# One 80-row product that spreads C, and an earlier collection of a state's sums, in two state-space stages

**Profiler page.** How to read it: one execution, slowest core, us unless ns; L and a number is a source line. 1 busy time by engine, 2 the same in 40 slices (tenths; PEclk the granted TensorE clock), 3 DMA queues, 4 the chain that set the end, 5 groups by cost and what they waited for, 6 DMA issues and landing times. The chain is left out here.

```text
span 4857.7 us, 67789 instructions
## 1 busy us (share of the span) xinstructions
PE 4011.3 (83%) x20144; PEld 2192.2 (45%) x20144; DVE 3603.6 (74%) x11339; ACT 2026.1 (42%) x4275; POOL 1682.9 (35%) x1642
## 2 busy tenths in 40 slices
PE   7999766999886788878878878754899979997799
PEld 4555322555552365655655656532233323332344
DVE  5777534787434699999999999954798958998211
ACT  2444322343223344444444444432566645664332
POOL 2222000332000144444444444410777747775000
PEclk9999767898567777777878878766899989999899
DMA  2000000000000000000000000000222212221000
GB/s 85 2 2 2 1 0 0 2 2 2 0 0 5 0 1 1 1 1 1 1 1 1 1 1 1 1 0 0 64 70 70 70 35 70 70 68 44 0 6 11
DMA packets 42631, 84.31 MB, mean 17 GB/s; under 512 B 4561, under 2 KB 8657, under 8 KB 42065
## 3 DMA queue, kind: packets, MB, share of 16 engines
q1 hardware_dynamic: 42032, 73.81, 4.9%
q10 hardware_dynamic: 288, 6.73, 0.3%
HBM read 77.90 MB, written 2.62 MB: 17 GB/s over the span
## 5 line engine op out<-in xcount | busy, mean ns | idle before, releaser
L1009 PE MATMUL bank<-a2kT,a2qx 128*128 128x32 f32 (+37 forms) x1024 | 513.0, 654 | 289.5 <-ACT a2ex L1159 289.5
L1280 POOL TENSOR_TENSOR a2ex<-a2ex,a2rest 128x512 f32<-128x512 f32 (+5 forms) x264 | 322.2, 1248 | 805.6 <-ACT a2rest L1170 805.6
L1136 DVE MATCH_REPLACE8 a2rest<-a2top,a2rest 128x40 f32<-128x40 f32 (+49 forms) x1440 | 600.1, 425 | 0.0
L1132 DVE MAX8 a2top<-a2rest 128x8 f32<-128x40 f32 (+49 forms) x1440 | 520.1, 425 | 0.0
L1033 PE MATMUL bank<-a2v,a2et 128*128 128x129 f32 (+10 forms) x2560 | 417.9, 298 | 25.2 <-ACT a2et L1181 25.2
L1009 PEld LDWEIGHTS bank<-a2kT,a2qx 128*128 128x128 f32 x1024 | 245.2, 297 | 422.7 <-issue 306.6
L1181 ACT ACTIVATE a2et<-bank 128x512 f32<-128x512 f32 (+2 forms) x344 | 186.8, 567 | 531.3 <-PE bank L1026 531.0
L1033 PEld LDWEIGHTS bank<-a2v,a2et 128*128 128x128 f32 (+10 forms) x2560 | 337.5, 193 | 101.3 <-ACT a2et L1181 47.5
L1968 POOL TENSOR_TENSOR mbbu<-mbdtu,mbbs 128x1024 f32<-128x1024 f32 x128 | 299.8, 2356 | 128.2 <-DVE mbhs L2004 103.8
L1968 POOL TENSOR_TENSOR mfbu<-mfdtu,mfbs 128x1024 f32<-128x1024 f32 x128 | 299.4, 2353 | 125.7 <-DVE mfhs L2004 104.1
L2004 DVE TENSOR_TENSOR_SCAN mbhs<-bank,mbbu 128x512 f32<-128x512 f32 x256 | 298.2, 1206 | 34.8 <-POOL mbbu L1968 34.8
(11 more groups left out here) (504 smaller groups left out, 8826.4 us busy)
## 6 DMA issues: line engine op xcount, KB each, us to landing
mfbs<-mfb_rows SPq DMA_DIRECT2D x128, 256.0 KB, 3.2
mbbs<-mbb_rows SPq DMA_DIRECT2D x128, 256.0 KB, 3.2
wts<-w_dram ACTq DMA_DIRECT2D x1, 5995.0 KB, 19.5
xT<-xT_dram SPq DMA_DIRECT2D x1, 2048.0 KB, 25.6
out_dram<-t8xn SPq DMA_DIRECT2D x8, 256.0 KB, 2.3
cst<-consts_dram SPq DMA_DIRECT2D x1, 986.0 KB, 19.4
mask<-masks_dram SPq DMA_DIRECT2D x1, 934.0 KB, 21.2
f_wi<-ints_dram ACTq DMA_DIRECT2D x1, 576.0 KB, 4.6
```

The lines of the kernel that those rows point to most:

```text
L1009: pe.matmul(s_ps[k][:, at:at + w], qx[X % 2][:, n, :, :].rearrange("p h q -> p (h q)"), kT[X // NG % 2][:, 0:w], start=True, stop=False, s ...
L1132: dve.max(top[p][:, r, n, :], tile_of(rest[p], k, at, i)).then_inc(found, 1)
L1136: dve.match_replace(left, top[p][:, r, n, :], left, TAKEN).then_inc(replaced if r < ROUNDS - 1 else taken, 1)
L1280: pool.tensor_tensor(ex[X % 2][:, at], ex[X % 2][:, at], rest[X % 2][:, at], ALU.subtract).then_inc(kept, 1)
```

**Old kernel.**

| | before |
|---|---|
| time, median of 3 runs | 4862.51 us (4848.75 to 4863.59) |
| profiled execution, its own time | 4859.55 us |
| its span | 4857.7 us |
| mean granted clock of TensorE | 0.841 |
| TensorE busy | 4011.3 us (83%) |
| VectorE busy | 3603.6 us (74%) |
| ScalarE busy | 2026.1 us (42%) |
| GpSimd busy | 1682.9 us (35%) |
| stage `mf`, first and last instruction | about 3377 to 3925 us |
| stage `mb` | about 3926 to 4479 us |

**Reference program.**

```python
def _mamba(x, W_in, W_conv, b_conv, W_x, W_dt, b_dt, A_log, Dp, W_out):
    xp, z = split(x @ W_in.T, 2)
    xc = silu(causal_depthwise_conv(xp, W_conv, taps=4) + b_conv)      # 256 inner channels
    dt, Bm, Cm = split(xc @ W_x.T, [8, 8 + 16])                        # 16 states
    dt = softplus(dt @ W_dt.T + b_dt)
    A = -exp(A_log)
    def step(h, inp):
        dt_t, u_t, B_t, C_t = inp
        h = h * exp(dt_t[:, :, None] * A) + (dt_t * u_t)[:, :, None] * B_t[:, None, :]
        y = einsum('bdn,bn->bd', h, C_t)
        return (h, y)
    y = scan(step, 0, (dt, xc, Bm, Cm)) + xc * Dp
    return (y * silu(z)) @ W_out.T
xn = _layernorm(x, ln_w, ln_b)
return x + 0.5 * (_mamba(xn, forward weights) + flip(_mamba(flip(xn), backward weights)))
```

**Patch.** C's three terms get places in one tile of 80 rows, at rows 0, 32 and 64, with zeros between them, and the selection matrix is repeated at the same rows. One product over 80 rows then gives what three products of 16 rows added up in PSUM. The setup of VectorE clears both C tiles and the selection matrix and copies the identity into three places of it. GpSimd writes the terms to their rows, waits for the setup once, and waits for its own last term at the end of each split. In states 1 to 15 TensorE now issues `collect` ahead of `extras`; in state 0 the order stays.

```diff
@@ -1758,20 +1758,21 @@
                 "ys_ready out_done summed a_ready")
             RING = 4
             b_loaded = sems(tag, " ".join(f"b_loaded{i}" for i in range(RING)))
-            rows_stored, rows_seen = sems(tag, "rows_stored rows_seen")
+            rows_stored, rows_seen, chain = sems(tag, "rows_stored rows_seen chain")
             XR = 2 * NS + DR
+            C_TERMS = [slice(32 * i, 32 * i + NS) for i in range(3)]
             b_rows = [nc.dram_tensor(tag + f"b_rows{i}", [NS, T], F32, kind="Internal") for i in range(2)]
             with ExitStack() as c:
                 taps = sb(tag + "taps", [P, DI, KC, P], F32, c)
                 diag = sb(tag + "diag", [P, DI, KC + 1, P], F32, c)
-                sel = sb(tag + "sel", [NS, NS, P], BF16, c)
+                sel = sb(tag + "sel", [C_TERMS[-1].stop, NS, P], BF16, c)
                 neg_a = sb(tag + "neg_a", [P, DI * NS], F32, c)
                 xp = sb(tag + "xp", [P, DI, T], F32, c)
                 xc = sb(tag + "xc", [P, DI, T], F32, c)
                 sz = sb(tag + "sz", [P, DI, T], F32, c)
                 xd = [sb(tag + f"xd{i}", [XR, T], F32, c) for i in range(2)]
-                c_left = sb(tag + "c_left", [NS, T], F32, c)
-                cs = [[sb(tag + f"cs{e}_{i}", [NS, T], BF16, c) for i in range(3)] for e in range(2)]
+                c_left = sb(tag + "c_left", [C_TERMS[1].stop, T], F32, c)
+                cs = [sb(tag + f"cs{e}", [C_TERMS[-1].stop, T], BF16, c) for e in range(2)]
                 pos = sb(tag + "pos", [P, DI, T], F32, c)
                 absdt = sb(tag + "absdt", [P, DI, T], F32, c)
                 dt = [sb(tag + f"dt{i}", [P, DI, T], F32, c) for i in range(2)]
@@ -1860,9 +1861,7 @@
                         def spread_c(G, p, n):
 
                             pe.wait_ge(hc_ready, G + 1)
-                            for i in range(3):
-                                mm = pe.matmul(c_ps[:, :], sel[:, n, :], cs[p][i][:, :], start=(i == 0), stop=(i == 2))
-                            mm.then_inc(c_done, 1)
+                            pe.matmul(c_ps[:, :], sel[:, n, :], cs[p][:, :], start=True, stop=True).then_inc(c_done, 1)
 
                         def collect(G, n):
                             for j in range(DI):
@@ -1915,8 +1914,11 @@
                                     spread_c(G + 1, 1 - e, 0)
                                 else:
                                     pe.wait_ge(hc_ready, G + 2)
-                                extras(b, e, n, more, first)
+                                if n == 0:
+                                    extras(b, e, n, more, first)
                                 collect(G, n)
+                                if n > 0:
+                                    extras(b, e, n, more, first)
 
                         pe.wait_ge(setup, 1 + DI)
                         for j in range(DI):
@@ -1945,13 +1947,14 @@
                         def split_c(q, p):
 
                             pool.wait_ge(x_taken, q + 1)
-                            pool.tensor_tensor(cs[p][0][:, :], xd[p][0:NS, :], C("ones")[0:NS, 0:1].to_broadcast([NS, T]), ALU.mult).then_inc(splits, 1)
+                            pool.tensor_tensor(cs[p][C_TERMS[0], :], xd[p][0:NS, :], C("ones")[0:NS, 0:1].to_broadcast([NS, T]), ALU.mult).then_inc(splits, 1)
                             pool.wait_ge(splits, 3 * q + 1)
-                            pool.tensor_tensor(c_left[:, :], xd[p][0:NS, :], cs[p][0][:, :], ALU.subtract).then_inc(splits, 1)
+                            pool.tensor_tensor(c_left[C_TERMS[1], :], xd[p][0:NS, :], cs[p][C_TERMS[0], :], ALU.subtract).then_inc(splits, 1)
                             pool.wait_ge(splits, 3 * q + 2)
-                            pool.tensor_tensor(cs[p][1][:, :], c_left[:, :], C("ones")[0:NS, 0:1].to_broadcast([NS, T]), ALU.mult).then_inc(splits, 1)
+                            pool.tensor_tensor(cs[p][C_TERMS[1], :], c_left[C_TERMS[1], :], C("ones")[C_TERMS[1], 0:1].to_broadcast([NS, T]), ALU.mult).then_inc(splits, 1)
                             pool.wait_ge(splits, 3 * q + 3)
-                            pool.tensor_tensor(cs[p][2][:, :], c_left[:, :], cs[p][1][:, :], ALU.subtract).then_inc(split_ready, 1)
+                            pool.tensor_tensor(cs[p][C_TERMS[2], :], c_left[C_TERMS[1], :], cs[p][C_TERMS[1], :], ALU.subtract).then_inc(split_ready, 1)
+                            pool.wait_ge(split_ready, q + 1)
 
                         def step_sizes(q, p):
                             pool.wait_ge(l_ready, q + 1)
@@ -1977,6 +1980,7 @@
                                 step_sizes(b + 1, 1 - e)
 
                         pool.sem_inc(bu_ready, RING)
+                        pool.wait_ge(setup, 1)
                         split_c(0, 0)
                         step_sizes(0, 0)
                         sequences(pool, sequence)
@@ -2013,7 +2017,13 @@
                                 dve.tensor_tensor(hc[p][:, :, :], hs[p][:, :, :], c_ps[:, :].unsqueeze(1).to_broadcast([P, DI, T]),
                                                   ALU.mult).then_inc(hc_ready, 1)
 
-                        dve.tensor_copy(sel[:, :, :], ident[0:NS, 0:NS].unsqueeze(2).to_broadcast([NS, NS, P])).then_inc(setup, 1)
+                        for e in range(2):
+                            dve.memset(cs[e][:, :], 0.0)
+                        dve.memset(sel[:, :, :], 0.0).then_inc(chain, 1)
+                        dve.wait_ge(chain, 1)
+                        for rows in C_TERMS:
+                            s = dve.tensor_copy(sel[rows, :, :], ident[rows, rows].unsqueeze(2).to_broadcast([NS, NS, P]))
+                        s.then_inc(setup, 1)
                         for j in range(DI):
                             for k in range(KC):
                                 dve.tensor_scalar(diag[:, j, k, :], ident, W(d + "wconv")[:, j * KC + k:j * KC + k + 1], None, ALU.mult)
```

**Estimate beforehand.** VectorE was taken to set the pace in the two state-space stages, TensorE binding only in states with taps or projections. From 4862 us: minus 48 for waits, plus 2 for order, plus 8 for setup, giving 4824 us, range 4806 to 4846.

**After the run.** New time over old: 0.9858, so faster.

The changed kernel takes 4790.67 us, median of 3 runs (4782.41 to 4794.88), where the kernel before takes 4862.51 us. The ratio is 0.9858, 95% interval 0.9824 to 0.9892. The gain of about 72 us is nearly twice the 38 us forecast, and the time lies under the forecast range of 4806 to 4846 us.

A forecast was written before the change was run, and what follows sets the result against it.

The forecast's parts named there:

- what one spread takes out of a round: TensorE, states with taps: two of three products go, spread 0.74 to about 0.28 us, round 4.38 to 3.92 us.
- 0.4 us of wait in each of two states: VectorE's wait for the spread in a round with taps: 0.4 us instead of 0.91; two such waits lose 0.5 each.
- the wait behind state 0: First wait of VectorE, after state 0 with two long extras and state 1 both get shorter: loses 0.9 us.
- plain states: States without taps or projections: VectorE sets the pace, with two scans 2.33 us, product with C 1.22, restart after 3.50.
- The waits ahead of the gate: VectorE's wait at the gate in the two state-space stages: loses about 0.5 us a batch row.
- The longer setup: Two more copies of 1.22 us and memsets ahead of TensorE's first work: 4 us a stage, 8 in all.
- The order: Collecting earlier frees nothing by itself; it delays taps by 1.8 us, nearly covered by ScalarE's slack: 2 us lost.
- The strongest way to the other side: Less busy TensorE gets half the clock in a quarter of 256 states, VectorE waits about 0.8 us each: about 4880 us.
- 48 were forecast: Shorter waits in both stages: about 3.5 and 3 us a batch row over seven of eight rows, 1 to 2 elsewhere.

**Why the prediction was right in its direction and too small.**

**The main cause.** A round is what TensorE issues for one state: the spread of C over the partitions, the state's taps or projections, and the collection of a state's product into the sums. TensorE was the late engine in states with taps or projections, and its round with two taps fell from 4.38 to 3.65 us, close to the 3.50 us that VectorE needs for a state anyway. So most of what VectorE waited for the spread of C went: its product with C waited 67.3 us over the two stages before and 14.0 after. The new spread did this alone. With the new spread and the old order the kernel took 4790.11 us, against 4790.67 with both parts of the change, and with the new order and the old spread it took 4856.86 us, where the kernel before took 4857.99 beside it.

**The step that failed: what one spread takes out of a round.** The prediction said that the spread falls from 0.74 to about 0.28 us, since products of the same 512 columns cost the same whatever their rows, so that a round falls to 3.92 us with 0.4 us of wait left in each. The columns' share was right: one product in place of three takes off 0.43 us with 16 rows and 0.44 with 80. With one product of 16 rows the round was 3.95 us, nearly the forecast one, and the kernel took 4803.6 us, 54.4 less than the kernel before beside it. But the rows were not free. A spread of 16 rows between f32 products of 128 rows costs about 0.30 us a round more than one of 80 rows: 3.95 against 3.65 us with one product, 4.38 against 4.09 with three. The trace of the kernel before has a sign of it in the loads: the spread's weights are loaded only when its product starts, after 0.76 us of idle, and the next taps' first weights likewise, while after the change the load of the spread starts 0.42 us ahead of its product. Part of the price stood in the prediction's own sum: collections and taps at 1.82 us between starts, of four products that run 0.43 us apart elsewhere (1.72). The page "TensorEngine Tiling (Array Packing)" of the Trainium skill says in its section "Key Properties" that a change of the tiling mode drains the engine, and under "Available Configurations" it lists row tilings of 32, 64 and 128 rows. The four rounds would fit that, since 0.29 to 0.30 us go with 80 rows and come back with 16. But no row shows that a product of 16 rows counts as another mode, or that a drain is what passes in that time, and no kernel spread C with a row count between 16 and 80. The price is shown; its mechanism stays open.

**What 0.3 us a round was worth.** The prediction left 0.4 us of wait in each of two states. In the changed kernel the states with two taps show 0.17 to 0.23 us or nothing. Against VectorE's 3.50 us a round of 3.92 us is late each time; one of 3.65 us is barely late, and the slack of the lighter states takes up the rest. Of the 67.3 us that the product with C waited, three products of 80 rows left 45.9, one of 16 rows 24.9, and one of 80 rows in the old order 12.8. So the row form takes 21.4 us of waiting if it changes first and 12.1 if it changes last, and the number of products 33.1 or 42.4. In time, 80 rows in place of 16 took the kernel with one product from 4803.6 to 4790.11 us; with the 8.4 us by which its setup is longer, that makes the row form worth about 22 us, an estimate from these runs.

**State 0, and the clock.** The prediction had the wait behind state 0, ahead of state 2's product with C, lose 0.9 us, without saying at which clock. State 0 has two long extras, the output projection and the opening of the sums. In the sequence of the kernel before from which its other rows come, they take 2.67 and 2.56 us by the distances of the starts, part of it at the lower clock:

```profile
3612.54 2.88 PE L1876 MATMUL bank<-mfys,wts 128*128 128x512 f32 x4
3615.21 2.72 PE L1882 MATMUL bank<-mfxc,mfdiag 128*128 128x512 f32 x4
```

The view of the stretch from 3614 to 3617 us has a granted clock of 0.52 (TensorE's lower level, 1.2 GHz), ahead of which TensorE had sat idle for 2.51 us, waiting for the product with C. In another sequence of the same kernel, after the same idle of 2.51 us, the same products ran at full clock:

```profile
3741.08 1.98 PE L1876 MATMUL bank<-mfys,wts 128*128 128x512 f32 x4
3742.90 1.88 PE L1882 MATMUL bank<-mfxc,mfdiag 128*128 128x512 f32 x4
```

VectorE then waited 1.26 us ahead of state 2, and 2.96 in the one at the lower clock. In the forward stage before, the eight sequences have eight such waits: 1.26 to 1.31 in three, 2.53 to 4.37 in five. After, they are 0.16 to 0.19 in four and 1.06 to 1.85 in four. So the short ones went from about 1.28 to 0.17 us, a loss of 1.1 us each, and the long ones got shorter but stayed above 1 us. The eight together fell from 19.7 to 6.9 us. Eight times 1.1 is 8.8; the other 4 us go with fewer and shorter long waits in this one profile, and nothing shows that the change caused that part. The dips come in both kernels, with 0.95 as the mean granted clock of the forward stage in each. They vary between kernels with the same spread, too: in the backward stage the changed kernel had slower output projections (823 ns a product against 642 with the old order) and waited 9.4 us ahead of `y_sum` against 3.4, and yet the times of the two kernels agree.

**The other terms.** VectorE paces plain states at 3.50 us before and after. The waits ahead of the gate, where VectorE takes the sums of a sequence over from TensorE, were to lose 7 us and lost 8.5. The longer setup was to cost 8 us and cost 8.4. The order was to free nothing and to lose 2 us to ScalarE; by itself it made no difference that the runs can tell (ratio 0.9991, 0.9977 to 1.0006): waits of 2.8 us for GpSimd and ScalarE came in, and 5.6 us went from the gate. The strongest way to the other side, a lower clock in a less busy stage, did not come: the granted clock is 0.95 in the forward and 0.94 in the backward stage, before and after, though TensorE's busy time in them fell from 974 to 815 us.

**The sum.** In the two profiles: waits of the product with C less by 53.3 where about 41 were forecast, gates 8.5, the wait for `y_sum` 5.1 where none was counted, setup 8.4 back: 58.5 us, and the two stages took 57.4 us less. What is left of the 72 us between the medians lies outside the stages: the profile of the changed kernel entered the first of them 6.7 us earlier on unchanged code, and the three runs of the kernel before spread over 15 us. By the medians of the later runs the gain is 67.9 us (4857.99 to 4790.11), and it splits into 54.4 for two products of 16 rows fewer, where 48 were forecast and the interval is about 45 to 71, and about 22 for the row form, where nothing was forecast, less 8.4 for the setup.

**What to carry to other kernels.**

Before a product with few rows is called cheap or equal, look at the weight loads on both sides of it: where they started only with their products, as here, the short form cost more than its columns, and zero rows that filled it up to 80 paid. Size a shortened round against the round of the engine that waits for it: here even the last 0.30 us, from 3.95 to 3.65 against VectorE's 3.50, took another 12.1 us of waiting away. Take durations for a sum from several repetitions of the loop, since one of them may have run in part at the lower clock, and add all labels of a wait before calling it shorter.

**What the runs showed of the hardware.**

Products of 16 rows between products of 128 rows cost 0.29 to 0.30 us a round more than as many products of 80 rows, with three or with one of them in a row (4.38 against 4.09 us, 3.95 against 3.65 us). The products of 80 rows, at about 0.22 us each, left the four products of taps and of collection at 1.72 us. Part of the price shows in the neighbours: four f32 products take 1.82 us beside a 16-row spread and 1.72 beside an 80-row one.

After the same idle of 2.51 us TensorE fell to its lower clock in one sequence (2.88 us for four products, a granted clock of 0.52 in the stretch from 3614 to 3617 us) and ran at the full clock in another (1.98 us, 1.00 from 3737 to 3745 us). The page "TensorE: Matmul & The Clock Gate" of the Trainium skill says, in "What's actually happening", that the clock is binary and set by how busy the engine has recently been; the granted clocks of 0.52 and 1.00 agree with two levels, and what made the difference between the two sequences these rows do not show.
